# Whole 128-wide products ahead of the second attention, a query projection moved ahead of the first maxima, and two bias loads moved behind the first key copies

## The chip, the cores and the metric

The kernel runs on the eight cores of one Trainium2 chip. Each core computes 256 of the 2048 tokens and no core waits for another. A core has TensorE (matrix products into PSUM, the memory of eight banks), VectorE, ScalarE and GpSimd for elementwise work, and SyncE, whose queue here issues the transfers. The profile writes them PE, DVE, ACT, POOL and SP. The metric is the device time of the slowest core in microseconds (us), as the median of three runs. Below, f32 and f16 are number formats, and a product "128x400" streams 400 columns through the array.

## The reference

Two transformer blocks over x (2048 tokens of 256 values), both attending to one context of 1601 rows:

```python
x = x + tanh(g_xattn[0]) * L0_xattn(layernorm(x), ctx)        # 16 heads of 16, alibi bias
x = x + tanh(g_ffn[0])   * L0_ffn(layernorm(x))               # product of operands quantised in blocks of 32
x = x + tanh(g_xattn[1]) * L1_xattn(layernorm(x), ctx, ctx)   # 16 heads of 64
x = x + tanh(g_ffn[1])   * L1_ffn(layernorm(x))               # 8 experts, the best 2 of each token

q = (query @ w_q); k = (key @ w_k); v = (value @ w_v)         # L1_xattn: 256 -> 16 heads of 64
attn = softmax(einsum('bhqd,bhkd->bhqk', q, k) * scale)
out  = einsum('bhqk,bhkd->bhqd', attn, v) @ w_o
```

The softmax subtracts each query's maximum over all 1601 keys, and this maximum is computed in a pass of its own before the scores are computed again, transposed, for the weighted sum.

## The kernel before

Each engine has a queue written out by hand; the waits are on semaphores. The order is fixed by the code, with small tables that say which piece of filling work stands in which slot.

**Precision.** Most inputs of a product are split into a high and a low f16 half, so a product in f16 takes three matmuls for each of two blocks of 128 contracted values, six in all (`split_product`).

**Start (up to about 43 us).** TensorE computes the keys of the first attention for four column chunks (`keys0`, numbers 0 to 7), with the transposes of the normalised tokens and the queries of pairs 0 and 1 (`queries0`) between them. ScalarE takes each result out of its bank as the high half, VectorE makes the low half. SyncE copies these halves onto other partitions ("stacked" keys, `stack`): the first copy, 801 columns for the first four heads, is needed by the first maxima. Its queue is in order: weights and context, the constant rows, the crossing table, the two biases `BO` and `FFB_ROW`, then a wait for the first four keys and the stacked copies.

**First maxima (about 24 to 41 us).** For 32 chunks TensorE computes scores of 128 queries against 400 keys into four banks in turn (`chunk`), and VectorE takes the maximum of each row (line 879). After every second chunk stands one piece out of the table `BETWEEN`: a tile of values (`values0`) or the queries of pair 2, ("q", 2), whose result ScalarE takes out with `queries0_full`. After the last chunk come the queries of pair 3, the last tile of values, and the transposes of the negated maxima (`turn_maxima`), which the scores wait for.

**First attention (to 141 us)**, four iterations of four heads.

**Chain (141 to 170 us).** The denominators of the last iteration, the values of the second attention for pair 0 (`values1`), the output projection, then the list `CHAIN`: values of pairs 0 to 2, keys of pair 1 (`keys1`), the transposes of the quantised tokens ("t"), the bias row of the feed-forward product, that product ("f"), more keys, transposes of the normalised tokens, keys of pair 2 and queries of pair 0 (`queries1`). VectorE works through normalisation and quantisation beside it.

**Second maxima of pair 0 (170 to 180 us)**: 16 chunks in two banks, with pieces of pair 2 and the queries of pair 1 between them (`AMONG`). Then `turn_maxima`, the queries of pair 2 and the **second attention**, eight iterations of two heads, whose iteration n also computes keys, values and queries of pair n+2. `AHEAD = 3`: pairs 0, 1, 2 are computed before it, pairs 3 to 7 in it. The experts follow from 361 us on.

**Width.** `tiled(wide, ...)` cuts a product's result rows: with `wide=P` (128) it is one matmul with 128 columns of weights, with 64 it is two matmuls with 64 columns each, that go to the lower and upper half of the array's columns. In the trace the first reads `128*128` and the second `128*64`. Everything of the second attention is cut to 64, except the keys of pair 0; the transposes, denominators and output of the first attention and the feed-forward product are whole.

Of the kernel before, what the change touches and what calls it, by code (L numbers as in the profile page):

```python
# [12 lines left out]
TC = T // CORES  # L13
P = 128
NT = TC // P
E = 256
KC = E // P
# [72 lines left out]
def program(nc, a, out):  # L90
# [5 lines left out]
    with es:  # L96
# [173 lines left out]
        def key_head(l, n, i):  # L270
# [6 lines left out]
        q0_bank = lambda p: BANK[{1: 3, 3: 5}.get(p, 7)]  # L277
        v0_bank = lambda t: BANK[3 + (t + 1) % 3]
        K0_PARTS = (range(0, 4), range(4, 6), range(6, 2 * NCH))
        BETWEEN = [("v", 0), ("v", 1), ("v", 2), ("v", 3), ("q", 2), ("v", 4), ("v", 5), ("v", 6), ("v", 7), ("v", 8),  # L280
                   ("v", 9), ("v", 10), ("v", 11)]
        Q0_SLOTS = {(0, 2): 4, (0, 10): 5, (1, 14): 6, (1, 17): 7}

# [54 lines left out]
        @block.sync  # L338
        def _(sp):
            def load(dst, src, s):  # L340
                sp.dma_start(dst, src).then_inc(s, 16)

            load(W0S[:, 0], a["wk0"].rearrange("(k p) n -> p k n", p=P), w0_loaded[0])
            for i, (c0, w) in enumerate(CHUNKS):
                load(CT[:, :, c0:c0 + w], a["ctx_t"].rearrange("(k p) c -> p k c", p=P)[:, :, c0:c0 + w], ctx_loaded[i])
            load(WQ0[:, :, :], a["wq0"].rearrange("(k p) n -> p k n", p=P), wq0_loaded)
            load(W0S[:, 1], a["wv0"].rearrange("(k p) n -> p k n", p=P), w0_loaded[1])
            load(QP[MAXROW:TERMS, :, :], a["query_rows"], qconst_loaded)
            sp.wait_ge(pads, 3)
            load(KP[MAXROW:TERMS, :, 0:C], a["key_rows"], kconst_loaded)  # L350
            load(XTAB[:, :, :], a["crossing"], xtab_loaded)
            load(BO[:, :], a["bo0"], bo_loaded)
            load(FFB_ROW[:, :], a["ffn_b"], ffb_loaded)

            def stack(n, cols, done):
                for src, to in ((K0H, HIGH), (K0L, LOW), (K0H, AGAIN)):
                    load(KP[to:to + 32, 2 * n:2 * n + 2, cols], src[32 * n:32 * n + 32, :, cols], done)

            half = CHUNKS[NCH // 2][0]  # L360
            sp.wait_ge(k0_hi, NCH)
            sp.wait_ge(k0_lo, NCH)
            stack(0, slice(0, half), stacked_first)
            sp.wait_ge(k0_hi, 2 * NCH)
            sp.wait_ge(k0_lo, 2 * NCH)
            stack(0, slice(half, C), stacked[0])
            for n in range(1, L0.iters):
                stack(n, slice(0, C), stacked[n])
            load(W1S[:, 0], a["wk1"].rearrange("(k p) n -> p k n", p=P), w1_loaded[0])
            load(W1S[:, 1], a["wv1"].rearrange("(k p) n -> p k n", p=P), w1_loaded[1])  # L370
            load(WO0[:, :, :], a["wo0"].rearrange("(n p) e -> p n e", p=P), wo_loaded[0])
            load(FW[:, :, :], a["ffn_w"].rearrange("(i p) e -> p i e", p=P), fw_loaded)
            load(WQ1[:, :, :], a["wq1"].rearrange("(k p) n -> p k n", p=P), wq1_loaded)
            load(WO1[:, :, :], a["wo1"].rearrange("(n p) e -> p n e", p=P), wo_loaded[1])

            def double_keys(p):

                s = p % RING
                sp.wait_ge(kv_hi, 8 * p + 8)
                load(KAB[s][64:128, 0, 0, 0:C], KAB[s][0:64, 0, 0, 0:C], k_dup[s])  # L380
                load(KAB[s][0:64, 0, 1, 0:C], KAB[s][64:128, 0, 1, 0:C], k_dup[s])

            def expert(e):
                if e == NEXP - 1:

                    sp.wait_ge(pv_done[1], (PAIRS - 2) * L1.units)
                elif e:

                    sp.wait_ge(e_low, 2 * e)
                else:  # L390

                    sp.wait_ge(wo_done[0], L0.iters + NT - 1)
                load(estage[e][:, 0:WHALF].rearrange("p (k f) -> p k f", k=KC), a["w1"][e].rearrange("(k p) f -> p k f", p=P), moe_loaded[e])
                load(estage[e][:, WHALF:2 * WHALF].rearrange("p (k f) -> p k f", k=4), a["w2"][e].rearrange("(k p) f -> p k f", p=P),
                     moe_loaded[e])

            for p in range(PAIRS):
                double_keys(p)
                if p:
                    expert(p - 1)  # L400
            expert(7)
            for i in range(NT):

                sp.wait_ge(mo_added, (NEXP - 1) * NT + i + 1)
                sp.dma_start(out[P * i:P * i + P, :], X[:, i, :]).then_inc(out_done, 16)
            sp.wait_ge(out_done, 16 * NT)
# [111 lines left out]
        def _(act):  # L518
# [186 lines left out]
            for s in K0_PARTS[2]:  # L705
                keys0_high(s)
            queries0_high(1)
            nc.scalar.activation(GATE[:, :], GRAW, ACT.Tanh).then_inc(gates, 1)
            for kind, i in BETWEEN:
                if kind == "v":  # L710
# [428 lines left out]
        def _(pe):  # L1139
# [75 lines left out]
            def keys1(p, c, third=None):  # L1215
                c0, w = CHUNKS[c]
                s = p % RING
                cols = slice(p * P, p * P + P)
                last = split_product(fill_bank(p, c)[:, 0:w], [lambda k, W=W: W[:, 0, k, cols] for W in (W1H, W1L)],
                                     [lambda k, X_=X_: X_[:, k, c0:c0 + w] for X_ in (CTH, CTL)],  # L1220
                                     only=None if third is None else range(2 * third, 2 * third + 2), wide=64 if p else P)
                if third in (None, 2):
                    last.then_inc(kv_k, 1)

            def values1(p, i, tiles=None):

                cols = slice(p * P, p * P + P)
                bank = fill_bank(p, NCH + i)
                for t in tiles or range(*VTILES[i]):
                    kr = keys(t)  # L1230
                    at = P * (t - VTILES[i][0])
                    last = split_product(bank[:, at:at + P], [lambda k, X_=X_: X_[:, k, t * P:t * P + P] for X_ in (CTH, CTL)],
                                         [lambda k, W=W: W[:, 1, k, cols] for W in (W1H, W1L)], wide=64)
                    if t == VTILES[i][1] - 1:
                        last.then_inc(kv_v, 1)

            def queries1(p, half=None):
                for k in range(KC) if half is None else (half,):
                    last = tiled(64, query_bank(p)[:, 0:TC], WQ1[:, k, p * P:p * P + P], YT[:, k, :], start=k == 0, stop=k == KC - 1)
                if half in (None, KC - 1):  # L1240
                    last.then_inc(q1_mm, 1)

# [20 lines left out]
            def chunk(l, n, c):  # L1263
# [34 lines left out]
                else:  # L1298
                    s = p % RING
                    if c == 0:  # L1300
                        pe.wait_ge(k_dup[s], 32 * (p // RING + 1))
                        pe.wait_ge(q1_hi, 4 * p + 2)
                        pe.wait_ge(q1_lo, 2 * p + 2)
                    last = tiled(64, o[:, 0:w], QA[:, s, at], KAB[s][:, 0, j, c0:c0 + w], start=True, stop=True)
                last.then_inc(mx_scored[l], 1)

            def turn_maxima(l, n):
# [165 lines left out]
                queries0(p)  # L1473
            for s in K0_PARTS[2]:
                keys0(s)
            pe.wait_ge(kconst_loaded, 16)
            pe.wait_ge(qconst_loaded, 16)
            pe.wait_ge(xtab_loaded, 16)
# [245 lines left out]
```

## Time and profile before

| | |
|---|---|
| median of 3 runs | 417.6 us (417.38 to 418.62) |
| profiled execution, its own time | 417.3 us |
| its span (slowest core, 5) | 415.3 us |
| spans of the cores | 413.5 to 415.3 us |
| TensorE busy | 390.0 us (94%) |
| VectorE busy | 315.4 us (76%) |
| ScalarE busy | 254.0 us (61%) |
| chain that ended last | PE 62%, DVE 26%, issue 4%, ACT 4%, DMA 3% |

### The profile page before, as it was taken

Reading aid. Unit: us, or ns where it says so; the run is one execution under the profiler, and the core shown is the slowest. Engines: PE = TensorE matmul, PEld = TensorE weight load, DVE = VectorE, ACT = ScalarE, POOL = GpSimd, SP = SyncE. Lnnn points to the kernel's source line nnn. Section 1 sums busy time; section 2 is a strip of 40 time slices with the busy share of each in tenths; the row PEclk is TensorE's granted clock in tenths of the full one; section 3 lists DMA queues with packets and bytes.
Section 4 is the critical chain, followed back from the end, with each engine's and each line's share of the span. In section 5 each row is a group of like instructions: output and inputs, shape, how many; then the busy total and the mean of one; then the engine's idle time right before and its main releaser. Section 6 shows DMA issues by size and latency. Waiting matters only on the chain.

```text
span 415.3 us, 11545 instructions; the slowest of 8 cores (413.5 to 415.3 us)
## 1 busy us (share of the span) xinstructions
PE 390.0 (94%) x4822; PEld 279.7 (67%) x4822; DVE 315.4 (76%) x607; ACT 254.0 (61%) x477; POOL 165.3 (40%) x162
## 2 busy tenths in 40 slices
PE   5989899999999999889999999999999988899997
PEld 5566544434433586556888888788888756588886
DVE  4889697949927586887988978789787989756443
ACT  2763767586597644767667767677675665315442
POOL 2331310059940400329765654657646694000000
PEclk9899999999999998999999999999999999999999
DMA  7949920000000100510311213122031420000000
GB/s 182 204 104 233 284 101 2 2 1 3 2 0 2 41 3 5 140 42 2 103 41 47 70 30 105 41 79 65 3 103 43 123 82 2 0 2 2 2 2 26
DMA packets 14629, 24.11 MB, mean 58 GB/s; under 512 B 1211, under 2 KB 9788, under 8 KB 14564
## 3 DMA queue, kind: packets, MB, share of 16 engines
q1 hardware_dynamic: 14161, 23.09, 20.5%
q8 instruction: 38, 0.62, 0.6%
q10 hardware_dynamic: 416, 0.28, 0.5%
q14 instruction: 14, 0.11, 0.1%
HBM read 17.37 MB, written 0.26 MB: 42 GB/s over the span
## 4 chain that ended last, share of the span: by engine, by line
PE 62%; DVE 26%; issue 4%; ACT 4%; DMA 3%; SPq 0%; POOL 0%; ACTq 0%; DVEq 0%; POOLq 0%
PE bank L1147 47%; PE bank L1376 12%; DVE MX L879 10%; DVE R L860 3%; DVE REC L902 3%; ACT PB L641 2%; DMA U<-ctx_t 2%; PE bank L1153 2%; DMA U<-W1H 1%; DVE U L951 1%; DVE WQ L951 1%; DVE ACC L936 1%; DVE ACC L964 1%; DVE W1H L951 1%; DVE U L860 1%
## 5 line engine op out<-in xcount | busy, mean ns | idle before, releaser
L879 DVE TENSOR_REDUCE MX<-bank 128x1 f32<-128x400 f32 (+1 forms) x256 | 132.8, 563 | 37.1 <-PE bank L1147 36.1
L641 ACT ACTIVATE PB<-bank 128x512 f32<-128x512 f32 (+1 forms) x208 | 120.9, 596 | 50.4 <-PE bank L1147 48.0
L513 POOL TENSOR_TENSOR ACC<-ACC,PB 128x512 f32<-128x512 f32 (+1 forms) x77 | 107.0, 1390 | 60.1 <-DVE ACC L936 31.9
L1147 PE MATMUL bank<-U 109*128 109x128 f16 (+4 forms) x328 | 65.0, 301 | 5.6 <-ACT PB L641 1.9
L1147 PEld LDWEIGHTS bank<-U 109*128 109x128 f16 x328 | 26.8, 97 | 38.9 <-ACT PB L641 20.5
L1376 PE MATMUL bank<-PB,U 128*32 128x256 f32 (+2 forms) x520 | 47.7, 389 | 0.1
L1376 PE MATMUL bank<-PB,R 128*64 128x256 f32 (+1 forms) x312 | 41.7, 380 | 0.0
L1147 PE MATMUL bank<-QA,R 128*64 128x256 f16 x312 | 39.7, 273 | 0.8 <-ACT PB L641 0.5
L1147 PE MATMUL bank<-QB,R 128*64 128x256 f16 x312 | 39.6, 272 | 0.0
L1147 PE MATMUL bank<-W1H,CTH 128*64 128x128 f16 x416 | 36.8, 219 | 0.0
L1147 PE MATMUL bank<-W1L,CTH 128*64 128x128 f16 x416 | 36.7, 219 | 0.0
L1147 PE MATMUL bank<-W1H,CTL 128*64 128x128 f16 x416 | 36.7, 219 | 0.0
L860 DVE SCALAR_TENSOR_TENSOR R<-bank,R 64x400 f16<-64x400 f32 (+1 forms) x48 | 27.6, 575 | 9.6 <-ACT R L575 8.4
L1147 PE MATMUL bank<-R,QA 128*64 128x401 f16 (+1 forms) x192 | 30.9, 338 | 2.5 <-DVE QA L871 1.1
L902 DVE RECIPROCAL REC<-bank 128x64 f32<-128x64 f32 x48 | 24.8, 537 | 10.3 <-PE bank L1147 9.1
L575 ACT ACTIVATE R<-bank 64x400 f16<-64x400 f32 (+1 forms) x48 | 24.0, 499 | 8.7 <-PE bank L1147 8.1
L754 ACT ACTIVATE PB<-bank 128x512 f32<-128x512 f32 (+1 forms) x32 | 17.0, 604 | 17.7 <-PE bank L1147 17.7
L1376 PEld LDWEIGHTS bank<-PB,U 128*32 128x32 f32 (+2 forms) x520 | 16.3, 113 | 16.8 <-issue 10.8
L1376 PEld LDWEIGHTS bank<-PB,R 128*64 128x64 f32 (+1 forms) x312 | 23.9, 137 | 5.4 <-ACT PB L641 0.3
L592 ACT ACTIVATE R<-bank 128x512 f32<-128x512 f32 (+1 forms) x24 | 12.1, 514 | 23.0 <-PE bank L1147 23.0
L1147 PEld LDWEIGHTS bank<-W1H,CTH 128*64 128x64 f16 x416 | 24.9, 110 | 1.0 <-issue 0.7
L1147 PEld LDWEIGHTS bank<-W1L,CTH 128*64 128x64 f16 x416 | 24.8, 110 | 0.8
(189 smaller groups left out, 765.1 us busy)
## 6 DMA issues: line engine op xcount, KB each, us to landing
S<-w SPq DMA_DIRECT2D x14, 512.0 KB, 5.6
R<-R SPq DMA_DIRECT2D x12, 200.1 KB, 3.3
U<-W1H SPq DMA_DIRECT2D x6, 200.1 KB, 4.2
U<-ctx_t SPq DMA_DIRECT2D x3, 400.0 KB, 9.6
R<-wk SPq DMA_DIRECT2D x1, 1024.0 KB, 8.7
R<-wv SPq DMA_DIRECT2D x1, 1024.0 KB, 11.1
WQ<-wq SPq DMA_DIRECT2D x1, 1024.0 KB, 14.3
WO<-wo SPq DMA_DIRECT2D x1, 1024.0 KB, 16.4
```

The lines of the kernel that those rows point to most:

```text
L513: nc.gpsimd.tensor_tensor(out=ACC[0:kr, n % 2, :], in0=ACC[0:kr, n % 2, :], in1=PB[0:kr, s % PR, :], op=ALU.add).then_inc(p_added, 1)
L575: nc.scalar.activation(KAB[s][rows, 0, j, c0:c0 + w], bank[rows, 0:w], ACT.Copy, scale=1 / WSCALE).then_inc(kv_hi, 1)
L592: nc.scalar.activation(V1[p % RING][0:kr, t0:t1, :], bank[0:kr, 0:(t1 - t0) * P].rearrange("p (t c) -> p t c", c=P), ACT.Copy, scale=1 / W ...
L641: nc.scalar.activation(PB[0:kr, s % PR, :], SBANK[s % 2][0:kr, :], ACT.Exp, scale=L.scale).then_inc(exp_done[l], 1)
L754: nc.scalar.activation(to[:, half], BANK[i % 4][:, :], ACT.Gelu, scale=1 / WSCALE).then_inc(done, 1)
L860: nc.vector.scalar_tensor_tensor(out=KAB[s][rows, 1, j, c0:c0 + w], in0=bank[rows, 0:w], scalar=1 / WSCALE, in1=KAB[s][rows, 0, j, c0:c0 + ...
L879: nc.vector.tensor_reduce(MX[:, i, qt, ch:ch + 1], MBANK[l][c % len(MBANK[l])][:, 0:w], axis=AX.X, op=ALU.max).then_inc(mx_reduced[l], 1)
L902: nc.vector.reciprocal(REC[:, at], EBANK[:, at]).then_inc(rec_done[l], 1)
L951: nc.vector.scalar_tensor_tensor(out=EW[e][1][:, half], in0=estage[e][:, half], scalar=WSCALE, in1=EW[e][0][:, half], op0=ALU.mult, op1=AL ...
L1147: last = mm(o[at:to], lhs[:, at:to], rhs, **flags)
L1153: mm(bank[:, 0:P], IDF[:, :], IDF[:, :], start=True, stop=True)
L1376: last = mm(OBANK[rows, 0:TC], v, PB[0:kr, s % PR, TC * j:TC * j + TC], start=t == 0, stop=t == KT - 1)
```

## The change

Three edits. The third projection `queries0(2)` leaves its slot in `BETWEEN` and stands directly behind the last keys, ahead of the waits for the stacked keys; ScalarE's two instructions on it move ahead of the tanh of the gates and of all values, and the tiles of values behind the old slot move up by one slot. The two bias loads stand behind the second stacked copy. And for pairs 0 to 2 keys, values and queries of the second attention, and the first 16 chunks of its maxima, are whole (`wide=P`) where they were cut to 64; the last tile of values, which has 65 keys, is then computed with 65 rows. GpSimd's and VectorE's queues have the same instructions in the same order.

```diff
-        BETWEEN = [("v", 0), ("v", 1), ("v", 2), ("v", 3), ("q", 2), ("v", 4), ("v", 5), ("v", 6), ("v", 7), ("v", 8),
+        BETWEEN = [("v", 0), ("v", 1), ("v", 2), ("v", 3), ("v", 4), ("v", 5), ("v", 6), ("v", 7), ("v", 8),
                    ("v", 9), ("v", 10), ("v", 11)]
...
             load(XTAB[:, :, :], a["crossing"], xtab_loaded)
-            load(BO[:, :], a["bo0"], bo_loaded)
-            load(FFB_ROW[:, :], a["ffn_b"], ffb_loaded)
...
             stack(0, slice(half, C), stacked[0])
+            load(BO[:, :], a["bo0"], bo_loaded)
+            load(FFB_ROW[:, :], a["ffn_b"], ffb_loaded)
...
             queries0_high(1)
+            for j in range(2):
+                queries0_full(2, j)
             nc.scalar.activation(GATE[:, :], GRAW, ACT.Tanh).then_inc(gates, 1)
...
-                                     only=None if third is None else range(2 * third, 2 * third + 2), wide=64 if p else P)
+                                     only=None if third is None else range(2 * third, 2 * third + 2), wide=64 if p >= AHEAD else P)
...
-                                         [lambda k, W=W: W[:, 1, k, cols] for W in (W1H, W1L)], wide=64)
+                                         [lambda k, W=W: W[:, 1, k, cols] for W in (W1H, W1L)], wide=64 if p >= AHEAD else P,
+                                         rows=P if p >= AHEAD else kr)
...
-                    last = tiled(64, query_bank(p)[:, 0:TC], WQ1[:, k, p * P:p * P + P], YT[:, k, :], start=k == 0, stop=k == KC - 1)
+                    last = tiled(64 if p >= AHEAD else P, query_bank(p)[:, 0:TC], WQ1[:, k, p * P:p * P + P], YT[:, k, :], start=k == 0, stop=k == KC - 1)
...
-                    last = tiled(64, o[:, 0:w], QA[:, s, at], KAB[s][:, 0, j, c0:c0 + w], start=True, stop=True)
+                    last = tiled(64 if n else P, o[:, 0:w], QA[:, s, at], KAB[s][:, 0, j, c0:c0 + w], start=True, stop=True)
...
             for s in K0_PARTS[2]:
                 keys0(s)
+            queries0(2)
             pe.wait_ge(kconst_loaded, 16)
```

TensorE's queue around the first maxima before, from the last keys (`CTH,S`) to the first chunk (`U`, and `IDP,XTAB` for its crossing part) and the first values (`S,CTH`):

```order
L1147 MATMUL bank<-CTH,S 128x400 x2
L1147 MATMUL bank<-CTL,S 128x400
L1147 MATMUL bank<-CTH,S 128x400
L1147 MATMUL bank<-U 128x128 [waits pads,idents,stacked_first,xtab_loaded,q0_lo,qconst_loaded,kconst_loaded]
L1147 MATMUL bank<-IDP,XTAB 128x128
L1147 MATMUL bank<-U 128x273
```

And in the changed kernel, where `YT,R` are the queries of pair 2:

```order
L1149 MATMUL bank<-CTH,S 128x400
L1149 MATMUL bank<-YT,R 96x256 [waits q0_full]
L1149 MATMUL bank<-YT,R 96x256
L1149 MATMUL bank<-U 128x128 [waits pads,idents,stacked_first,xtab_loaded,q0_lo,qconst_loaded,kconst_loaded]
L1149 MATMUL bank<-IDP,XTAB 128x128
L1149 MATMUL bank<-U 128x273
```

The two matmuls of pair 2 stood behind the tenth chunk and now stand ahead of the wait for the stacked keys.

TensorE's queue in the chain before, from the transposes ("t") over the bias row, one chunk of keys and the feed-forward product (`FWT,YT`) to the next keys:

```order
L1171 MATMUL bank<-IDF,Y 128x128 [waits xd_ready,osb_done0]
L1171 MATMUL bank<-IDF,Y 128x128 x3
L1506 MATMUL bank<-FFB_ROW,ONES 128x256 [waits ffb_loaded,x_added0]
L1506 MATMUL bank<-FFB_ROW,ONES 128x256
L1147 MATMUL bank<-CTH,W1H 64x400 [waits x_added0]
L1147 MATMUL bank<-CTH,W1H 64x400
L1147 MATMUL bank<-CTL,W1H 64x400 x2
L1147 MATMUL bank<-CTH,W1L 64x400 x2
L1147 MATMUL bank<-CTH,W1H 64x400 x2
L1147 MATMUL bank<-CTL,W1H 64x400 x2
L1147 MATMUL bank<-CTH,W1L 64x400 x2
L1511 MATMUL bank<-FWT,YT 128x256 [waits yt_evac]
```

The same place in the changed kernel:

```order
L1510 MATMUL bank<-FFB_ROW,ONES 128x256 [waits ffb_loaded,x_added0]
L1510 MATMUL bank<-FFB_ROW,ONES 128x256
L1149 MATMUL bank<-CTH,W1H 128x400 [waits x_added0]
L1149 MATMUL bank<-CTL,W1H 128x400
L1149 MATMUL bank<-CTH,W1L 128x400
L1149 MATMUL bank<-CTH,W1H 128x400
L1149 MATMUL bank<-CTL,W1H 128x400
L1149 MATMUL bank<-CTH,W1L 128x400
L1515 MATMUL bank<-FWT,YT 128x256 [waits yt_evac]
```

Nothing changes place here; twelve half matmuls have become six whole ones, between neighbours that are whole in both kernels.

## Rows read from the trace of the kernel before

**Rows 1.** Cores: span and mean granted clock.

```profile
core 5: 415.3 us, clock 0.992
```

**Rows 2.** Chain of waits, core 5: start, length in us, what.

```profile
19.29 4.82 DMA U<-W1H
```

**Rows 3.** Timeline of VectorE, core 5: start, length, instructions, [idle before].

```profile
24.84 5.25 DVE L879 TENSOR_REDUCE MX<-bank 128x1 f32<-128x401 f32 x10
30.39 11.04 DVE L879 TENSOR_REDUCE MX<-bank 128x1 f32<-128x401 f32 x22 [0.30 <-PE bank L1147]
```

**Rows 4.** Timeline of TensorE, core 5, around the first maxima.

```profile
24.35 0.22 PE L1147 MATMUL bank<-U 109*128 109x128 f16 x1 [1.63 <-DMA U<-W1H]
...
29.07 1.05 PE L1147 MATMUL bank<-YT,R 128*96 128x256 f32 x4
29.95 0.22 PE L1147 MATMUL bank<-U 109*128 109x128 f16 x1
```

**Rows 5.** Stretch, core 2: width; PE, PEld, DVE, ACT, POOL busy; clock; DMA share, GB/s.

```profile
24.00:28.00 4.00, 3.98 (x28) 3.10 (x29) 2.44 (x5) 1.38 (x5) 1.15 (x1) 0.60 0.33 67
```

**Rows 6.** Timeline of VectorE, core 7, at the first maximum.

```profile
25.44 1.06 DVE L879 TENSOR_REDUCE MX<-bank 128x1 f32<-128x401 f32 x2 [0.35 <-PE bank L1147]
```

**Rows 7.** Transfers, core 5: queue, size, us from issue to landing.

```profile
BO<-bo SPq DMA_DIRECT2D x1, 128.0 KB, 15.0
```

**Rows 8.** Stretch of core 5 before the stacked keys land, columns as in rows 5.

```profile
21.00:22.00 1.00, 1.00 (x8) 0.59 (x6) 0.06 (x1) 0.97 (x3) 0.94 (x2) 1.00 0.74 165
```

**Rows 9.** Timeline of TensorE, core 5: whole products, small and large.

```profile
43.08 0.28 PE L1147 MATMUL bank<-U 109*128 109x128 f16 x2
43.19 0.22 PE L1147 MATMUL bank<-XTAB,IDP 128*128 128x128 f16 x1
...
136.14 0.33 PE L1147 MATMUL bank<-CTH,W1L 128*128 128x400 f16 x1
136.31 0.33 PE L1147 MATMUL bank<-CTH,W1H 128*128 128x400 f16 x1
```

**Rows 10.** Weight loads by shape, core 5: busy us, mean ns, idle before.

```profile
L1147 PEld LDWEIGHTS bank<-XTAB,IDP 128*128 128x128 f16 x48 | 4.0, 97 | 0.1
```

**Rows 11.** Timeline of TensorE, core 5, in the chain.

```profile
141.37 0.67 PE L1147 MATMUL bank<-OO,SEL 128*128 128x256 f32 x2 [0.58 <-ACT OO L623]
141.97 0.25 PE L1147 MATMUL bank<-W1H,CTH 128*64 128x128 f16 x2
...
144.62 0.22 PE L1147 MATMUL bank<-W1H,CTL 128*64 128x128 f16 x2
144.77 1.22 PE L1147 MATMUL bank<-S,OO 128*128 128x256 f32 x4
...
155.27 0.63 PE L1171 MATMUL bank<-IDF,Y 128*128 128x128 f32 x4 [0.77 <-DVE Y L806]
155.82 1.13 PE L1506 MATMUL bank<-FFB_ROW,ONES 1*128 1x256 f32 x4
156.88 0.36 PE L1147 MATMUL bank<-CTH,W1H 128*64 128x400 f16 x2
...
161.77 0.34 PE L1147 MATMUL bank<-CTL,W1H 128*64 128x400 f16 x2
161.94 0.34 PE L1147 MATMUL bank<-CTH,W1L 128*64 128x400 f16 x2
```

**Rows 12.** Timeline of VectorE, core 5, at the output projection and the second maxima.

```profile
145.51 0.48 DVE L927 SCALAR_TENSOR_TENSOR X<-bank,GATE,X 128x256 f32<-128x256 f32 x1 [0.27 <-PE bank L1147]
...
170.87 8.49 DVE L879 TENSOR_REDUCE MX<-bank 128x1 f32<-128x401 f32 x16 [0.55 <-PE bank L1147]
```

**Rows 13.** Stretch 157 to 161 us of core 5: columns as in rows 5.

```profile
157.00:161.00 4.00, 4.00 (x18) 2.58 (x17) 1.35 (x3) 1.01 (x2) 0.00 (x0) 0.57 0.00 0
```

**Rows 14.** Timeline of TensorE, core 5, ahead of the second attention.

```profile
179.84 1.08 PE L1147 MATMUL bank<-YT,WQ 128*64 128x256 f32 x8
180.90 0.30 PE L1147 MATMUL bank<-QA,R 128*64 128x256 f16 x2
```

## The prediction, made before the changed kernel was run

> **What bounds the kernel now.** I read the spans of the cores, then the chain of waits, then the two places of the change in the timelines of TensorE and VectorE, and last the granted clock by stretches. The slowest core spans 415.3 us [rows 1] and the others begin at 413.5 us, so an edit counts only as far as it shortens all of the slow cores. At the start the chain runs through a transfer, the stacked keys, which land 4.82 us after their issue at 19.29 us [rows 2]. TensorE stands idle 1.63 us for them [rows 4]. But the chain names only the last of two near ends: VectorE takes its first maximum at 24.84 us and from there to 41.4 us pauses once, 0.30 us [rows 3]. Ten maxima in 5.25 us and 22 in 11.04 us are 0.50 to 0.53 us each, 1.01 us for two. TensorE needs 0.34 us for two chunks of 400 columns (0.17 us each [rows 9]) and 0.66 us for the tile of values behind them (six matmuls of 256 columns, at 0.055 us for 128 [rows 9]), 1.00 us together. So the first maxima hang on VectorE, and only the pause is to be had. In the chain of products from 141 to 170 us the two take turns: TensorE to the output projection, VectorE's normalisation and quantisation until 155.27 us, where TensorE has been idle for 0.77 us, then TensorE through transposes, bias row, keys and feed-forward product [rows 11]. The second maxima are VectorE's again: 16 in 8.49 us without a pause [rows 12].
>
> **Part 1, the queries of pair 2 ahead of the wait.** Nothing is added or taken away: two products, 0.88 us on TensorE (29.07 to 29.95 us, four records) [rows 4], leave the slot between the tenth and eleventh chunk. A tile of values takes that slot, 0.66 us, so the eleventh chunk comes 0.22 us earlier from this alone. At the new place they fill 0.9 us of the 1.63 us idle [rows 4] and cost nothing; they end near 23.5 us and the first chunk was at 24.35 us. If the stacked keys came more than 0.9 us earlier they would begin to cost. The pause of VectorE, 0.30 us [rows 3], is what the eleventh chunk caused, so the gain lies between 0.2 and 0.3 us; with the first chunk a little earlier too (part 2) all of it goes, and I take 0.3. On ScalarE two instructions of 0.5 us each move ahead of the tanh and the first values. The first tile of values is taken out up to 1 us later, but its bank is next wanted by the fourth tile, three slots of 1.00 us on, so nothing waits. GpSimd gets its part of pair 2 earlier and feeds no one before the first iteration's maxima. The tail behind the last chunk (queries of pair 3, last tile of values) stays as it is, 1.5 us, and moves with VectorE.
>
> There is a second effect, on the clock. Core 2 idled here like core 5 and was granted 0.60 of the clock from 24 to 28 us [rows 5]: up to 4 times 0.40, 1.6 us of full-speed work lost, part of which reached its maxima. With 0.9 us of the hole filled this should become rarer. It removes one of the ways in which a core becomes slow, not the one that core 5 had. I take 0.1 us for it.
>
> **Part 2, the bias loads.** 128 KB leave the queue ahead of the first stacked copy. The transfers moved 165 GB/s in the microsecond at 21 us, at a share of 0.74 [rows 8], and the load, issued far earlier, took 15.0 us to land [rows 7], which puts it in the same crowd as the stacked keys. 128 KB at 165 GB/s are 0.8 us: the bound on one side. The other is 0, where the stacked keys' own latency is what is left. On core 5 VectorE is busy until 24.84 us, so an earlier chunk is worth nothing beyond closing the pause. On core 7 VectorE did wait, 0.35 us, for the first chunk [rows 6], and gains up to that. For the slowest core I take 0. Both biases are needed much later, the one in the first iteration of the attention and the other at 155.82 us [rows 11]. The stacked copies of the next heads, which now stand behind them in SyncE's queue by about a microsecond of issue, are needed only after the transposed maxima.
>
> **Part 3, whole products.** The stream itself is no faster. A pair of halves of 400 columns goes by in 0.17 us (161.77 to 161.94 us) [rows 11] and so does a whole one (136.14 to 136.31 us) [rows 9]. A pair of 128 columns takes 0.056 us (141.97 to 144.62 us, 47 steps) [rows 11], and a whole one no more (two from 43.08 to 43.19 us, 0.055 us each) [rows 9]. What there is to gain stands at the seams between whole and cut products. Four whole f32 records followed by a whole product take 0.88 us (29.07 to 29.95 us) [rows 4]; four followed by a cut one take 1.06 us (155.82 to 156.88 us) [rows 11]: 0.18 us for the seam. Two take 0.44 us by that measure and 0.60 us before cut values (141.37 to 141.97 us), 0.16 us. The other direction, cut to whole, is 0.15 us from 144.62 to 144.77 us where the step is 0.056 us: 0.09 us.
>
> The Trainium skill (TensorEngine Tiling (Array Packing), Tiling Modes, Key Properties) says that changing the tiling mode drains the TensorE. [...]
>
> The seams that go, and what each is worth on the path:
> - denominators to values to output projection, 0.16 + 0.09 = 0.25 us. VectorE then waits 0.27 us for the output [rows 12], so all of it counts but no more than 0.27: 0.25.
> - output projection to values: behind it TensorE has 0.77 us of slack [rows 11]. Nothing.
> - bias row to keys, keys to feed-forward product, feed-forward product to keys: 0.18 + 0.09 + 0.18 = 0.45 us on TensorE. The first two are on the path to the feed-forward product; the third is in front of the keys that ScalarE and VectorE must split before VectorE normalises again. 0.4.
> - transposes to the keys of pair 2, with the queries of pair 0 behind them: 0.15, and the first chunk follows from them.
> - inside the 16 chunks of the second maxima VectorE has no pause [rows 12], and all instructions there change width together: 0.
>
> And two seams appear. The transposes of the maxima remain cut, the queries of pair 2 behind them are whole, and the scores are cut. Before, these queries took 0.85 us of stream from 179.84 us, and the scores began at 180.90 us [rows 14], 0.2 us later, as they also wait for ScalarE's copy of the maxima. The seams cost 0.09 + 0.18 us, of which 0.2 was idle anyway: -0.07.
>
> Part 3 is 0.25 + 0.4 + 0.15 - 0.07 = 0.73 us. Bounds: 0 if the seam is the f32 result's own and stays; 1.2 us if all seams are 0.2 and on the path.
>
> **The sum.** 0.3 + 0.1 + 0 + 0.7 = 1.1 to 1.2 us, off the profiled execution's 417.3 us (415.3 of span and 2.0 around it): 416.1 to 416.2. The median of the runs lies 0.3 us above that execution, so I predict 416.4 us, at a measurement that tells 0.3% (1.25 us) from no change. It falls right at this line.
>
> **Rivals.**
> 1. Small whole products stream slower (slower). The trace has whole products of 128 columns only in short runs between others [rows 9], while pairs 0 to 2 bring 234 in long runs. Loading whole weights takes 97 ns [rows 10]; if it could not be overlapped in a long run, a product would take 97 instead of 56 ns, 41 more. Ahead of the output projection stand 48 of them (2.0 us), then 132 before the transposes (5.4 us less 0.8 of slack), then 24 (1.0 less about 0.5). That is 7 us on the path less the 1.2 gained, 423 to 424 us. It decides from about 10 ns more per product. For it: loads take longer than the stream of such a product. Against it: the products at 43.08 us each had their own weights and kept 0.056 us. The skill has this case: TensorE: Matmul & The Clock Gate (Back-to-back issue gap) gives about 81 ns per matmul at 128 columns with its weight load; by that, 25 ns more each, an estimate of 2.6 us slower, 420 us. The short runs of this trace disagree with it.
> 2. The seam isn't the width (f32 results drain for their own reasons, or the next product's weights load late). Then part 3 is 0 and the time 417.2 us, no change. For it: two of the seams I measured follow f32 products. Against it: the comparison of 0.88 and 1.06 us is f32 on both sides.
> 3. The clock is granted differently in the chain. From 157 to 161 us core 5 ran at 0.57 [rows 13], 4 times 0.43, 1.7 us of full-speed work lost, of which VectorE's part of the path hides some; most other cores kept 1.00 there, behind the same idle 0.77 us and the one-row bias product [rows 11]. If whole products keep the clock up on all cores, the slowest core is up to 1.2 us shorter yet: 415.2 us. If the longer idle (TensorE arrives about 0.2 us earlier there) costs more cores their clock, nothing is added to a maximum that already holds it, unless one core has two drops or a longer one: 417.7 us.
>
> **Chances.** My forecast 0.54 (own range 415.9 to 417.0, half of it under the line of 416.35); rival 1 0.08; rival 2 0.16; rival 3 0.22, of which 0.15 are the better side. Faster by over 0.3%: 0.27 + 0.15 and a little, 0.43. Within 0.3%: 0.27 + 0.16 + 0.05, 0.48. Slower: 0.09. The range reaches from rival 3's good side to its bad one, 415.2 to 417.8 us.
>
> **What would show it.** VectorE's maxima from 24.8 us on without the pause of 0.3 us, and its transposed maxima 0.3 us earlier on undisturbed cores; TensorE's idle time before the first chunk under 0.9 us. Denominators to values 0.44 instead of 0.60 us, four bias records to keys 0.88 instead of 1.06 us. Small values at 0.056 us per product, 48 in 2.7 us: a figure near 0.08 or 0.10 makes the forecast wrong and rival 1 right. Seams unchanged would be rival 2. Clock 1.00 from 157 to 161 us on all cores would be rival 3, and its good side.

## The result: 416.2 us, 0.4% faster

| | before | changed |
|---|---|---|
| median of the runs | 417.6 us | 416.21 us (7 runs) |
| profiled execution, its own time | 417.3 us | 415.61 us |
| its span (slowest core, 5) | 415.3 us | 413.6 us |
| spans of the cores | 413.5 to 415.3 us | 411.9 to 413.6 us |
| TensorE busy, matmul records | 390.0 us, 4822 | 387.8 us, 4512 |
| VectorE busy | 315.4 us | 315.6 us |

The ratio is 0.996, with an interval of 0.9944 to 0.9976. A second set of runs of the same kernel gave 0.9962 (0.995 to 0.9974). The predicted time was 416.4 us. Two of the seven executions of the changed kernel (451 and 471 us) had cores with a clearly lower granted clock; the ratios and mean spans below leave such executions out, and without them this median is 415.93 us.

To find where the 1.7 us of span went I cut each core's span at five events that both kernels have: VectorE's last step on the first maxima (`MS<-MX`), the first addition of the attention's output (`X<-bank,GATE`), the first transposes of the chain, the last transposes of the chain, and the second `MS<-MX`. The table is worked out from their starts in the timelines.

| stage | before | changed |
|---|---|---|
| start to first maxima done | 41.46 (core 5); 40.9 to 42.8 (all) | 41.41; 40.0 to 41.4 |
| to the output's addition | 104.0 | 103.8 |
| to the first transposes | 9.76 | 9.75 |
| to the last transposes | 10.37 (cores 0, 5); 9.07 (the others) | 9.05 (all) |
| to the second maxima done | 13.75 | 13.49 |
| to the end | 235.88 | 236.0 |

Apart from the first row, and one core whose last stage took 0.6 us more before (in the later runs single cores, up to 1.2 us more), cores agree within 0.2 us. So core 5 gained 0.05 us at the start, 0.24 in front of the output, 1.32 between the transposes, 0.26 ahead of the second maxima, and lost 0.19 behind them.

**The start.** The timelines of TensorE and VectorE on core 5 of the changed kernel (start, length, instructions, idle time before and its releaser), the latter behind the dots:

```profile
22.23 1.03 PE L1149 MATMUL bank<-YT,R 128*96 128x256 f32 x4
24.56 0.22 PE L1149 MATMUL bank<-U 109*128 109x128 f16 x1 [1.30 <-DMA U<-W1H]
...
24.99 16.38 DVE L881 TENSOR_REDUCE MX<-bank 128x1 f32<-128x401 f32 x32 [0.39 <-PE bank L1149]
41.41 0.20 DVE L897 TENSOR_REDUCE MS<-MX 128x8 f16<-128x32 f32 x1
```

and its chain of waits at the same place:

```profile
18.97 5.35 DMA U<-W1H
```

The queries of pair 2 are in the hole, and the pause of 0.30 us [rows 3] is gone. On this core, though, the stacked keys took 5.35 us to land where they had taken 4.82 [rows 2], and VectorE waited 0.39 us for the first chunk. TensorE still stood idle for 1.30 us ahead of it, where the prediction had under 0.9 us; on core 1 it was 1.19 us, on the other six 0.16 to 0.35 us, as the keys were there earlier. That is why core 5 kept its 41.4 us while the mean of the eight cores fell by 1.0 us in this execution.

**The chain.** TensorE of the changed kernel, core 5, from the denominators to the output projection, then from the transposes to the keys behind the feed-forward product:

```profile
141.34 0.67 PE L1149 MATMUL bank<-OO,SEL 128*128 128x256 f32 x2 [0.58 <-ACT OO L623]
141.85 0.22 PE L1149 MATMUL bank<-W1H,CTH 128*128 128x128 f16 x1
...
144.47 0.22 PE L1149 MATMUL bank<-W1H,CTL 128*128 128x128 f16 x1
144.53 1.21 PE L1149 MATMUL bank<-S,OO 128*128 128x256 f32 x3
...
154.96 0.63 PE L1173 MATMUL bank<-IDF,Y 128*128 128x128 f32 x4 [0.62 <-DVE Y L808]
155.52 1.13 PE L1510 MATMUL bank<-FFB_ROW,ONES 1*128 1x256 f32 x4
156.58 0.34 PE L1149 MATMUL bank<-CTH,W1H 128*128 128x400 f16 x1
...
157.44 0.33 PE L1149 MATMUL bank<-CTH,W1L 128*128 128x400 f16 x1
157.61 1.89 PE L1515 MATMUL bank<-FWT,YT 128*128 128x256 f32 x8
159.34 0.33 PE L1149 MATMUL bank<-CTH,W1H 128*128 128x400 f16 x1
...
164.01 0.76 PE L1173 MATMUL bank<-IDF,Y 128*128 128x128 f32 x4 [1.13 <-DVE Y L788]
164.60 0.33 PE L1149 MATMUL bank<-CTH,W1H 128*128 128x401 f16 x1
```

Starts have to be compared here, not lengths, since pipelined matmuls overlap. The denominators are 0.51 us ahead of the values, where it was 0.60, and the last value 0.06 ahead of the output, where it was 0.15 [rows 11]. The 48 values between take 47 steps from 141.85 to 144.47 us, 0.056 us each. The bias row, however, still stands 1.06 us ahead of the keys, exactly as before [rows 11].

**The clock.** Core 5, 157 to 161 us: width; PE, PEld, DVE, ACT, POOL busy; clock; DMA share and GB/s.

```profile
157.00:161.00 4.00, 4.00 (x23) 2.80 (x22) 2.52 (x6) 1.45 (x3) 0.00 (x0) 1.00 0.00 0
```

It was 0.57 there before [rows 13]. This alone is the 1.3 us of the fourth stage: cores whose clock had not fallen took 9.07 us before and take 9.05 now.

**The end of the second maxima**, core 5 of the changed kernel: TensorE, then VectorE.

```profile
177.82 0.27 PE L1149 MATMUL bank<-IDH,MS 128*64 128x128 f16 x2 [0.97 <-DVE MS L897]
178.03 1.13 PE L1149 MATMUL bank<-YT,WQ 128*128 128x256 f32 x4
179.09 0.30 PE L1149 MATMUL bank<-QA,R 128*64 128x256 f16 x2
...
169.08 8.38 DVE L881 TENSOR_REDUCE MX<-bank 128x1 f32<-128x401 f32 x16 [0.51 <-PE bank L1149]
```

From the whole queries to the cut scores is 1.06 us, and between cut ones it was the same 1.06 us [rows 14], so no seam shows there. What has grown is the step from the cut transposes to the queries in front of them: 0.21 us, where it was 0.12 (179.72 to 179.84 us on core 5).

### The profile page after: what moved, and what is told of

It reads as the page before. It is cut to its first block, busy times and chain, and to the rows that moved or that the text cites. A ratio compares the mean times of both kernels' runs of the same rounds, so it can differ in the third digit from the quotient of the medians.

```text
span 413.6 us, 10925 instructions; the slowest of 8 cores (411.9 to 413.6 us)
## 1 busy us (share of the span) xinstructions
PE 387.8 (94%) x4512; PEld 278.1 (67%) x4512; DVE 315.6 (76%) x607; ACT 253.9 (61%) x477; POOL 165.0 (40%) x162
## 4 chain that ended last, share of the span: by engine, by line
PE 60%; DVE 26%; DMA 5%; issue 5%; ACT 4%; SPq 0%; POOL 0%; ACTq 0%; DVEq 0%; POOLq 0%
PE bank L1149 46%; PE bank L1379 11%; DVE MX L881 9%; DVE R L862 3%; DVE REC L904 3%; ACT PB L641 2%; DMA U<-ctx_t 2%; PE bank L1155 2%; DMA S<-w 2%; DMA U<-W1H 1%; DVE WQ L953 1%; DVE U L953 1%; DVE ACC L938 1%; DVE ACC L966 1%; DVE W1H L953 1%
## 5 line engine op out<-in xcount | busy, mean ns | idle before, releaser
L1149 PE MATMUL bank<-W1L,CTH 128*64 128x128 f16 (+2 forms) x338 | 36.7, 219 | 0.0
L1149 PE MATMUL bank<-W1H,CTL 128*64 128x128 f16 (+2 forms) x338 | 36.7, 219 | 0.0
L1149 PE MATMUL bank<-W1H,CTH 128*64 128x128 f16 (+2 forms) x338 | 36.7, 219 | 0.0
L1149 PE MATMUL bank<-R,QA 128*64 128x400 f16 (+3 forms) x176 | 30.7, 337 | 2.5 <-DVE QA L873 1.0
L454 POOL TENSOR_SCALAR U<-ACC 96x512 f16<-96x512 f32 x6 | 3.8, 635 | 53.2 <-ACT ACC L534 53.1
L1149 PEld LDWEIGHTS bank<-W1L,CTH 128*64 128x64 f16 (+2 forms) x338 | 23.7, 107 | 1.1
```

What stands on the lines that cost most here:

```text
L1149: last = mm(o[at:to], lhs[:, at:to], rhs, **flags)
```

## The experiments

My theory after reading the result was that the three edits add, each with its own place: the start is worth what the query's slot and the transfer give, the whole products are worth the seams, and the clock is a matter of chance. The rivals were that most of it is the transfer, or most of it is the whole products keeping the clock up. For small differences I also compared, beside the ratios, the mean span over all cores and executions, which is steadier than the slowest core: 414.45 us for the kernel before (34 executions, standard error 0.06), 412.92 for the changed one (5, 0.12).

**The start alone.** All products cut as before, query and biases moved.

```diff
+            queries0(2)                      # ahead of the waits, out of BETWEEN
+            load(BO[:, :], a["bo0"], bo_loaded)     # behind the second stacked copy
+            load(FFB_ROW[:, :], a["ffn_b"], ffb_loaded)
```

> The changed kernel with all products of the second attention cut to 64 again: only the third query projection moved and the biases moved. Theory (the gain has a start part, which closes VectorE's pauses in the first maxima, and a seam part): VectorE's 32 first maxima take 15.9 us on cores where the stacked keys are early (16.2 to 16.7 before) and 16.4 where they are late; every later stage as in the kernel before (104.03 us from the transposed first maxima to the first addition of the output, 13.75 us from the second transposes of the chain to the second transposed maxima). Time 0.5 to 0.8 us under before, ratio 0.998 to 0.999. Rival (the start gives nothing, what moved there is the phase of the clock): 32 maxima as before, ratio 1.000.

Measured: 416.72 us, ratio 0.9973 (0.9958 to 0.9988); mean span 413.67, that is 0.78 less. The stages behind the start are those of before (104.03, 9.06, 13.76), but for one core whose last stage took 1.2 us more.

**The query alone**, the first line of that diff.

> Kernel before with the third query projection moved alone. Theory (TensorE paces the first maxima until the eleventh chunk, so the slot matters, but the late stacked keys hold the first chunk): the pause of 0.30 us goes, a pause of about 0.4 us stays at the first chunk on cores whose stacked keys land after 24 us; maxima 16.2 to 16.4 us, 0.2 to 0.4 us gained. Rival (this move alone makes the whole start gain): 15.9 us on all cores. Second rival: the projection ahead of the wait delays the first chunk on cores where the keys land early, 0 gained.

Measured: 416.97 us, ratio 0.9979 (0.9963 to 0.9995); mean span 0.46 less. VectorE's first maxima on core 0, then on core 2:

```profile
25.11 15.85 DVE L881 TENSOR_REDUCE MX<-bank 128x1 f32<-128x401 f32 x32
...
25.58 16.38 DVE L881 TENSOR_REDUCE MX<-bank 128x1 f32<-128x401 f32 x32 [0.70 <-PE bank L1149]
```

Both runs of 32 are shown without a pause, and yet one is 0.53 us longer. This is how I found what the runs of the kernel before had hidden. 15.85 us are 0.495 each, VectorE back to back. The first products of two pairs of chunks on core 2:

```profile
25.15 0.22 PE L1149 MATMUL bank<-U 109*128 109x128 f16 x1 [1.64 <-DMA U<-W1H]
...
26.27 0.22 PE L1149 MATMUL bank<-U 109*128 109x128 f16 x1
```

Where the stacked keys come late TensorE has no lead, and its pairs of chunks that include a piece from the crossing table take 1.12 us with the values behind them, against VectorE's 0.99 (the prediction had reckoned 1.00 for every pair), so VectorE waits a little before many of the maxima. The trace merges waits this small into the run. The ten maxima in 5.25 us before [rows 3] were such a case: 0.525 each.

**The biases alone**, the last two lines of the diff.

> Kernel before with the two bias loads moved alone. Theory: the stacked keys land up to 0.8 us earlier after their issue (4.5 to 5.3 us before, 4.0 to 4.5 then) on most cores, TensorE starts the first chunk earlier by as much, and the early slots no longer leave VectorE waiting; 0.2 to 0.4 us gained with the pause at the eleventh chunk smaller than 0.30 us. Rival (128 KB are lost in the crowd of transfers): landing as before, nothing gained.

Measured: 416.91 us, ratio 0.998 (0.9965 to 0.9995); mean span 0.37 less. VectorE on core 2, where the keys came early:

```profile
25.56 4.90 DVE L879 TENSOR_REDUCE MX<-bank 128x1 f32<-128x401 f32 x10
30.63 11.04 DVE L879 TENSOR_REDUCE MX<-bank 128x1 f32<-128x401 f32 x22 [0.17 <-PE bank L1147]
```

Ten maxima now take 4.90 us instead of 5.25 to 5.31, and the query's pause is 0.17 us. Whether the keys are early is read from the transfers. The issues of the first stacked keys, on core 7 of the kernel before and core 0 of the changed one (queue, size, us to landing):

```profile
U<-W1H SPq DMA_DIRECT2D x2, 100.1 KB, 4.9
```

```profile
U<-W1H SPq DMA_DIRECT2D x2, 100.1 KB, 2.9
```

These two are ends. Over the eight cores of three profiles each, the mean is 4.2 us with the biases ahead (before, query alone, whole products alone; range 3.0 to 5.5) and 3.6 with them behind (changed, start alone, biases alone; 2.7 to 4.6): 0.6 us less, on a spread of over 2 us. The keys were late, by the length of the maxima, on 6 of 8 cores before (one of them with a low clock there) and on 2 of 8 in the changed kernel. In three later profiles with the biases behind (the changed kernel again and the first two experiments after it) the mean is 3.6 again. The two sets show that the place of the loads matters; that the bytes ahead are the reason was not tried by itself, for instance with more of them.

So the start has two parts. From the subtraction with which VectorE ends its own work on the keys to the end of the maxima, the query's move is worth 0.26 us on every core, and late keys cost 0.54 us in the maxima and up to 0.8 at the first of them (0.70 on the core above).

**The whole products alone.**

```diff
-... wide=64)
+... wide=64 if p >= AHEAD else P)      # keys, values, queries; chunks with 64 if n else P
```

> Kernel before with whole products for pairs 0 to 2 and the first 16 maxima alone. Theory (only seams next to a path that TensorE holds count): 103.77 instead of 104.03 us to the first addition of the output, 9.05 us between the transposes of the chain on cores with full clock as before, 13.49 instead of 13.75 us to the second transposed maxima, 0.1 us more behind them: 0.4 us in all, ratio 0.999. Rival (whole products keep the clock up): no core of any run is granted less than 1.00 in the chain, 1.3 us more gained whenever a core of the kernel before has the drop, ratio 0.996 to 0.997.

Measured: 418.05 us over all 12 executions, ratio 0.9993 (0.9971 to 1.0014). The times alone would say nothing; in the profile one core had a clock drop at the start (maxima 18.3 us long) and at least two had late keys. The stages say more, and are the changed kernel's: 103.76, 9.05, 13.49 on every core and 236.0 on all but one (236.4). The seams are therefore 0.26 + 0.02 + 0.26 - 0.13 = 0.41 us. The mean span is 0.65 less (standard error 0.12). The parts by mean span, 0.78 and 0.65, make 1.43, and the changed kernel has 1.53: within the errors they add.

**The changed kernel again**, beside the kernels below.

> The changed kernel once more, beside the three below. Theory (the parts add up): mean over all cores of the span 1.4 to 1.6 us under the kernel before, ratio 0.996 to 0.997. Of that 0.8 is the start and 0.4 the seams. Rival (whole products also keep the clock in the chain): the second transposes of the chain come 9.05 us behind the first on all eight cores again, and the mean granted clock over all runs is over 0.994, where 34 runs of the kernel before had 0.9930. If the clock is not kept, one core in eight or so has 10.4 us there.

Measured: 416.08 us, ratio 0.9962 (0.995 to 0.9974), mean span 412.98, 1.59 us under the kernel before beside it (414.57). The stages behind the start are as in the first profile, but for one core with 0.7 us more in the last. Of these 1.59 us, 0.78 are the start and 0.41 the seams by their stages; what the other 0.4 us are stays open.

**The bias row ahead of the transposes.** The one row of biases needs nothing from the transposes, and TensorE idled 0.62 us in front of them.

```diff
+                    for t in range(NT):
+                        mm(FFBANK[t][:, 0:E], ONES[0:1, :], FFB_ROW[:, :], start=True, stop=False)
                     pe.wait_ge(osb_done[0], L0.iters)
                     pe.wait_ge(xd_ready, 1)
                     turn(Y, BANK[5]).then_inc(yt_done, 1)
-                    for t in range(NT):
-                        mm(FFBANK[t][:, 0:E], ONES[0:1, :], FFB_ROW[:, :], start=True, stop=False)
```

> The changed kernel with the bias row of the feed-forward product ahead of the chain's first transposes, in TensorE's idle time there, instead of behind them. Theory (the seam between the one-row product and its neighbours is not one of width and stays, and from the first to the second transposes the path is TensorE's bias row, keys, then ScalarE and VectorE without a pause): row and seams, about 1.1 us, fill the 0.6 to 0.8 us of idle, the first transposes come 0.3 to 0.5 us later, the keys behind them start 0.5 instead of 1.6 us after the transposes, and the second transposes come 0.5 to 0.7 us earlier in all; 0.6 us gained over the changed kernel, ratio to before 0.994 to 0.995. Rival (VectorE's own chain bounds this stretch, not TensorE): first transposes later, second not earlier, 0.0 to 0.3 us slower than the changed kernel.

Measured: 415.25 us, ratio 0.9942 (0.993 to 0.9954), the fastest of all; mean span 412.12, 0.86 under the changed kernel beside it. TensorE, then VectorE, on core 1:

```profile
152.94 0.33 PE L1149 MATMUL bank<-CTH,W1L 128*128 128x401 f16 x1
153.21 1.13 PE L1507 MATMUL bank<-FFB_ROW,ONES 1*128 1x256 f32 x4
154.26 0.66 PE L1173 MATMUL bank<-IDF,Y 128*128 128x128 f32 x4
154.75 0.33 PE L1149 MATMUL bank<-CTH,W1H 128*128 128x400 f16 x1
155.78 1.89 PE L1515 MATMUL bank<-FWT,YT 128*128 128x256 f32 x8
...
156.51 1.18 DVE L862 SCALAR_TENSOR_TENSOR R<-bank,R 64x400 f16<-64x400 f32 x2 [1.48 <-ACT R L575]
157.72 0.48 DVE L1066 SCALAR_TENSOR_TENSOR X<-bank,GATE,X 128x256 f32<-128x256 f32 x1
```

The transposes now come 0.37 us later (10.12 us behind the addition instead of 9.75), and the keys 0.49 us behind them instead of 1.62: 0.76 us, and all of it reaches the last transposes (7.91 us instead of 9.05). This says two things. Here the path runs through TensorE up to these keys. And the seam belongs to this product wherever it stands: 1.05 us for four records of 256 columns also between whole neighbours, where the eight of the feed-forward product with their 128 rows take 1.72 (155.78 to 157.50 us), and 0.10 us more in front of it (152.94 to 153.21 instead of 0.17). That its single row is the reason is the obvious reading, but no run varied the rows alone.

**The third queries cut again.** Only pairs 0 and 1 have whole queries, so the products between the cut transposes and the cut scores are cut too.

```diff
-                    last = tiled(64 if p >= AHEAD else P, query_bank(p)...
+                    last = tiled(64 if p >= AHEAD - 1 else P, query_bank(p)...
```

> The changed kernel with the queries of pair 2, between the transposed maxima and the first scores of the second attention, cut to 64 again. Theory: their two seams were the only ones added; without them the first score comes 1.18 us after the transposed maxima as in the kernel before, not 1.27, and the stage behind the second maxima is 0.1 us shorter (235.9 instead of 236.0 us). Rival (that 0.1 us has another cause, the phase of the first pieces of the attention): 236.0 as in the changed kernel. No verdict by the time is expected.

Measured: 415.54 us, ratio 0.9951 (0.9939 to 0.9963), but the mean span is that of the changed kernel (412.91 and 412.98), so no gain is shown by the times. By the stages there is one: the last is 235.9 us in the mean instead of 236.0. TensorE on core 4:

```profile
177.94 0.27 PE L1149 MATMUL bank<-IDH,MS 128*64 128x128 f16 x2 [0.97 <-DVE MS L897]
178.07 1.08 PE L1149 MATMUL bank<-YT,WQ 128*64 128x256 f32 x8
179.12 0.30 PE L1149 MATMUL bank<-QA,R 128*64 128x256 f16 x2
```

From the transposes to the scores is 1.18 us against 1.27: the whole queries cost 0.09 to 0.10 us here. All of it lies in front of them (0.13 us against 0.21); behind them it is 1.05 and 1.06 us, so the second seam costs nothing that can be seen.

**Mixed widths.** The pieces between the second maxima's chunks are cut and the chunks whole, which puts two seams at each chunk.

```diff
-... wide=64 if p >= AHEAD else P)
+... wide=64 if p >= AHEAD or third is not None else P)    # the pieces among the chunks; values and queries alike
```

> The changed kernel with the 16 chunks of the second maxima whole but the pieces among them (keys and values of pair 2, queries of pair 1) cut to 64. Theory (a seam costs 0.09 us towards whole and 0.17 us towards cut, whatever the product): some 14 pieces with two seams each lengthen TensorE's work there by 3 to 3.6 us; VectorE's 16 maxima, 8.4 us without a pause in both kernels, get pauses and take 10 to 11.5 us. Rival (the seam belongs to f32 results alone): 8.4 to 8.9 us, no pauses but at the two halves of the queries.

Measured: 418.99 us in one execution; the stage before the second maxima's end is 16.50 us on all eight cores instead of 13.49, the others are unchanged. TensorE, then VectorE, on core 5:

```profile
172.45 0.22 PE L1149 MATMUL bank<-W1H,CTL 128*64 128x128 f16 x2
172.60 0.34 PE L1149 MATMUL bank<-R,QA 128*128 128x400 f16 x1
172.88 0.25 PE L1149 MATMUL bank<-W1H,CTH 128*64 128x128 f16 x2
...
172.25 0.57 DVE L881 TENSOR_REDUCE MX<-bank 128x1 f32<-128x400 f32 x1 [0.28 <-PE bank L1149]
172.98 0.57 DVE L881 TENSOR_REDUCE MX<-bank 128x1 f32<-128x400 f32 x1 [0.16 <-PE bank L1149]
```

A pair of 128 columns is 0.15 us ahead of a whole chunk, where its step is 0.056, and the chunk is 0.28 ahead of the next pair, where it streams in 0.17: 0.09 and 0.11 us. This is the seam by itself, in f16 on both sides, and it settles that the change of width is what costs. Whether the time goes into emptying the array or into weights that load late is not settled: the load of the whole chunk's weights is recorded from 172.60 us, with its product, while between products of one width in the changed kernel it starts 0.16 or 0.17 us ahead (169.06 us for a chunk at 169.22, core 5). VectorE, which took a maximum every 0.52 us, takes one every 0.73 or 0.74.

## Why the prediction came out near, step by step

The time was met by a sum in which several terms were off in opposite directions. The start was forecast at 0.4 us and gave 0.78 of mean span; the whole products were forecast at 0.73 us and gave 0.41 in the stages. That 0.4 and 0.7 make nearly what 0.78 and 0.41 do is luck, and so is it that the slowest core had a clock drop to lose.

- **The query's slot (0.3 us): right.** 0.26 us on every core that can be compared. The idle time left in front of the first chunk was not under 0.9 us on the two cores with late keys (1.30 and 1.19).
- **The clock at the start (0.1 us): not told apart.** Before, core 2 had such a drop and the changed profile has none, but it was seen again in the whole products alone and on one core of the earlier bias row, which has the moved query. It is not abolished.
- **The biases (0 us): the step that failed.** "VectorE is busy until 24.84 us, so an earlier chunk is worth nothing beyond closing the pause" took the run of ten maxima for saturated (VectorE busy without a gap). At 0.525 us each it was not. The edit is worth 0.37 us of mean span by itself and 0.32 on top of the query (0.78 less 0.46).
- **Denominators, values, output (0.25 us): right.** The stage is 0.26 us shorter, VectorE's wait of 0.27 [rows 12] is gone. The parts are spread otherwise than forecast: denominators to values gave 0.09 and not 0.16 (0.51 us, where I had expected 0.44; the other 0.07 stayed with whole neighbours and is no seam of width), the values themselves 0.03, values to output 0.09, and from the output product's start to VectorE's addition it is 0.69 us (144.53 to 145.22) instead of 0.74.
- **Bias row, keys, feed-forward product (0.4 us): wrong, 0.02.** Two errors. The seam of 0.18 behind the row is not one of width; comparing 0.88 and 1.06 us [rows 4, 11] I took two f32 products of 256 columns for alike, but the first has 128 rows and the second a single one. And the other two seams did go but lie on no path. This is core 7 of the kernel before, whose clock was full: TensorE, then VectorE.

```profile
158.39 0.34 PE L1147 MATMUL bank<-CTH,W1L 128*64 128x400 f16 x2
158.66 1.99 PE L1511 MATMUL bank<-FWT,YT 128*128 128x256 f32 x8
160.59 0.36 PE L1147 MATMUL bank<-CTH,W1H 128*64 128x400 f16 x2
...
159.31 1.18 DVE L860 SCALAR_TENSOR_TENSOR R<-bank,R 64x400 f16<-64x400 f32 x2 [2.41 <-ACT R L575]
160.52 0.48 DVE L1064 SCALAR_TENSOR_TENSOR X<-bank,GATE,X 128x256 f32<-128x256 f32 x1
```

  Keys to product was 0.27 us and is 0.17, product to keys was 1.93 and is 1.73: 0.3 us of TensorE's time. But VectorE waits for ScalarE's copy of the keys ahead of both, and from there it works without a pause through the additions to the normalised tokens, before as after. In the changed kernel:

```profile
158.34 1.18 DVE L862 SCALAR_TENSOR_TENSOR R<-bank,R 64x400 f16<-64x400 f32 x2 [2.25 <-ACT R L575]
159.56 0.48 DVE L1066 SCALAR_TENSOR_TENSOR X<-bank,GATE,X 128x256 f32<-128x256 f32 x1
...
161.74 1.18 DVE L862 SCALAR_TENSOR_TENSOR R<-bank,R 64x400 f16<-64x400 f32 x2
163.54 0.73 DVE L788 TENSOR_SCALAR Y<-X,MV,RS 128x256 f32<-128x256 f32 x2
```

  I had the chain of core 5, whose clock was low there: in that profile TensorE was late on cores 5 and 0 alone, and the chain ran through TensorE for that reason.
- **Transposes to the keys of pair 2 (0.15 us): right, 0.16.** From the last transposes to the first maximum 5.07 us instead of 5.23 (164.01 to 169.08; before 165.64 to 170.87).
- **Inside the second maxima (0 us): 0.11.** 8.38 us instead of 8.49 [rows 12]. Again small waits merged into a run, and some may be left: 8.38 us are 0.524 for each maximum, against 0.495 back to back. The prediction called this stage VectorE's for want of a pause, by the reading that failed at the biases.
- **The two new seams (-0.07 us): right in sign, -0.13.** But 0.09 of it is the seam in front of the queries, which had been reckoned as hidden in part, and the 0.18 behind them did not show (1.06 us in both kernels).
- **Part 3 together: 0.73 forecast, 0.41 measured** in the stages.
- **What the slowest core gained beyond this** is the clock: 1.3 of its 1.7 us, rival 3 on its good side. Without it core 2 (415.2 us before) would have set the time.

**Rival 1 is false**: 0.056 us per whole product, 48 in a row with their own weights. The Trainium skill (TensorE: Matmul & The Clock Gate, Back-to-back issue gap) has about 81 ns per matmul at 128 columns with its load; the trace does not agree with it here, and the measurement decides. **Rival 2 is false** for the seams between cut and whole products that could be measured; it holds behind the bias row, and for 0.07 of the 0.16 us behind the denominators. **Rival 3 is open in its general form.** The fall between the transposes was seen on 4 of 32 cores in the profiles of kernels with cut products (before and the first three experiments) and on none of 48 with whole ones. The mean clocks over all executions are mixed evidence. Among the last runs, cores at 0.988 or less are 17 of 88 before and 0 of 144 in the three kernels with whole products. But in the earlier ones they are 42 of 272 before, 13 of 96 with the biases alone, 8 of 88 with the start alone and 5 of 96 with the query alone, all cut, against 9 of 72 with the whole products alone; and the changed kernel's first runs have 3 of 40. The clock at the start is mixed in. The 0.65 us of mean span that the whole products gave, where their stages give 0.41, would fit a kept clock; the difference of 0.24 is about two standard errors. What lets the clock fall or stay in that place no run here tells.

## What to carry to other kernels

Count the seams between whole and column-cut products rather than the products: here each cost 0.1 to 0.2 us of TensorE's time, nothing was to be had from the width itself, and only the seams in front of an engine that waits came back as time. Before a run of instructions in a profile is taken for saturated, divide its length by the count and compare with the same instruction back to back: 0.525 against 0.495 us was the whole difference between "worth nothing" and 0.3 us. And read a chain of waits on a core with full clock, too: the chain of a core whose clock has fallen names TensorE for work that is hidden everywhere else. The profile's idle time in front of the chain's transposes was worth more than the stages gained by all the widths: the bias row moved into it gave 0.8 us.

## What the runs showed of the hardware

- The product with one row of weights (1*128, 256 columns, f32) has a seam to its neighbours like that of a change of width: 1.05 to 1.06 us for its four records in either place against 0.88 for four of 96 columns with 128 rows, and 0.10 us in front.
- The seam between widths is 0.09 us from cut to whole and 0.11 from whole to cut in f16, and between f16 and f32 products 0.09 to 0.10 from cut to whole; from whole to cut it was 0.09 (denominators), 0.20 (feed-forward product) or not to be seen (queries of pair 2).
- The same copy of 100 KB took from 3.0 to 5.2 us to land from core to core in one and the same program (the query alone), and with 128 KB less ahead of it 0.6 us less on average. The bias load itself, 15.0 us before [rows 7], took 2.2 us at its new place.
